# A state-space stage in another order, a later second bias and unread products in a mixture of experts, and scores ahead of transposes in a cross-attention stage

## The chip, the cores and the metric

The kernel is one program on one core of a Trainium2 chip. The metric is the device time of one execution, in microseconds (us). Five engines run side by side, each in the order of its own instruction list, and wait for each other on semaphores: PE (matrix products and transposes), DVE (vector work), ACT (activation functions), POOL (here: indirect DMAs, spreading and masking copies) and SP (DMA issue). PE's weight loads are listed apart, as PEld. PE's clock has two levels, 2.4 GHz (shown as a granted clock of 1.00) and 1.2 GHz (0.50).

## What is computed

A decoder of twelve residual stages, each `x = x + f(layernorm(x))`, on x of 8 sequences x 128 tokens x 256 channels in float32. Three stages matter here, the program's stages 8, 9 and 10:

```python
# stage 8: eight experts, the best two of each token (E=8, K=2, H=256, F=1024)
logits = xf @ gate_w + gate_b
top_val, top_idx = jax.lax.top_k(logits, K)
comb = jnp.einsum('tk,tke->et', softmax(top_val), onehot) * alpha[:, None]
for w1, b1, w2, b2, w in experts:
    out += (gelu(xf @ w1 + b1) @ w2 + b2) * w[:, None]

# stage 9: convolution of width 4, scan over time with 64 states, skip with D
x_conv = causal_depthwise_conv(x, conv_w, conv_b)
Bmat, Cmat, delta = split(x @ Wxproj.T);  delta = softplus(delta)
h[t] = exp(-exp(A_log) * delta[t]) * h[t-1] + delta[t] * Bmat[t] * (x_conv @ Winproj.T)[t]
out = (Cmat * h) @ Woutproj.T + D * x_conv

# stage 10: cross-attention over channels, 8 heads; q = normalised x, k = v = context
qk = einsum('bdm,bdn->bmn', qh, kh) * scale
ret = einsum('bmn,bcn->bcm', softmax(qk), vh)
```

## The kernel before

The whole activation x stays on the chip, tokens on the 128 partitions. The stages run one after the other; an engine enters a stage when DVE has raised `stage_done` at the end of the one before. The order on each engine is the order of the code, written out by hand; a stage has one function for each engine that works in it.

**Norm.** Every stage begins with the layer norm (`dve_norm`, `pe_norm`, `act_norm`; `pe_norm_rows` in stage 8): BN_STATS of x on DVE (L268), a few small steps on DVE from L282 on, a square root on ACT, the normalised rows on DVE (L302), 16 transposes on PE (L1517 in stage 8) and copies on ACT (L314). Where the stage before is listed in `takes_stats`, that stage has made the statistics itself. Stage 9 isn't listed, so stage 10 begins with 8 BN_STATS.

**Stage 8.** `pe_dispatch`: the routing logits (`pe_route`, L1097, 16 products of only 8 columns, in two passes each), then, after DVE has ranked the logits, prefix counts (L1522, L1524); after DVE has worked out places (`dve_places`), the lists of slots (L1530); after DVE has worked out the combination weights, their transposes into banks 1 and 2 (L1542). DVE copies those (L1734) and raises `coefs_copied`. Then `pe_bias` multiplies the weights with the second biases b2 (8 rows, L1548) into banks 3 to 6, and `dve_experts` adds them to x (L1755) before its loop. `pe_experts` runs over 23 tiles of 128 token slots: transposes of gathered rows (`turn`, L1558), the first layer (`upper`, L1572, 16 products), and the second layer of the tile before (`lower`, L1583, 8 products). The rows of a tile are gathered by an indirect DMA on POOL (L1779), issued when DVE has the slot rows (L1675), and SP loads the tile's first-layer weights. `upper(1)` waits for `bias_added`, since the bias stands in its banks. After the last tile the results come back from memory (SP, L1813) and DVE adds them to x (L1769).

**Stage 9.** DVE makes the convolution in `xc`: one multiplication (L2238) and three taps (L2243), each tap for both halves of the channels; then the skip part `dx` = D * xc (L2248). PE multiplies the normalised x with wB, wC and wD (L2302) into banks 0 and 1, 2 and 3, 4 and 5, and, when the convolution is done (`aux3_ready`), xc with wIn into banks 6 and 7 (L2308). DVE and ACT then take turns: softplus of delta (DVE L2254, L2255, L2257; ACT L2291, L2293; DVE L2259), the decay (ACT L2295), the input (DVE L2264, L2269), the scan (DVE L2274) and the product with C (DVE L2278). After that come the outputs, sequence by sequence in four banks in turn: PE multiplies with wOut (L2318) and adds the skip part by two products of `dx` with the identity (L2320), DVE adds the bank to x (L2282).

**Stage 10.** 32 units u of two heads each, four to a sequence. A unit goes from PE (scores, L918) to DVE (maxima, L700), ACT (exponentials, L987), PE (8 transposes, L689), DVE (one copy, L705) and PE again (`mix`, L930, once in two units). Scores have two buffers: `scores(u + 2)` needs the exponentials of u. In each turn of the loop of `pe_chan` the transposes of u are first and the scores of u + 2 second, and in `dve_chan` the copy of u first and the maxima of u + 2 second. Once a sequence there are also the transposed sums (PE L695), a reciprocal (DVE L714), and an output of three DVE instructions (L962, L964, L268).

## Time and profile before

| | |
|---|---|
| median of 3 runs | 2189.98 us (2186.18 to 2193.6) |
| the profiled execution | 2190.37 us, span of its profile 2188.2 us |
| PE busy | 1954.2 us, 89% of the span |
| DVE busy | 1097.8 us, 50% |
| ACT busy | 777.7 us, 36% |
| POOL busy | 459.8 us, 21% |
| granted PE clock, mean | 0.936 |
| stage 8 | about 1578.8 to 1806.9 us of the span |
| stage 9 | about 1806.9 to 1858.7 us |
| stage 10 | about 1858.7 to 1975 us |

The shares are means over twelve stages with different limits; the three stages above take 396 us together, 18% of the span. Times in rows of the timeline are us from the start of the span. A matrix product in float32 is recorded as two passes, so `x32` in a row of PE stands for 16 products; a transpose is one pass.

### The profile page before, as it was taken

The page shows a single profiled execution, that of the slowest core. Times are in us where ns is not written, and L with a number is a line of the kernel's source. Part 1 is how long each engine was busy: PE and PEld are TensorE (multiplying, and loading weights), DVE is VectorE, ACT ScalarE, POOL GpSimd, SP SyncE. Part 2 cuts the span into 40 slices and gives each one's busy share as a digit, 9 for nine tenths or more (in the row PEclk, how much of TensorE's full clock was granted, in tenths as well). Part 3 has the DMA queues.
Part 4 walks back from the last instruction along what each step waited for, and adds up shares of the span by engine and source line. Part 5 has one row for each costly group of instructions (what it writes and reads, how often), then busy time and mean ns, then how long its engine had stood idle before and what let it go on. Part 6 is the DMA issues. An engine that isn't in the chain of part 4 may idle for free.

```text
span 2188.2 us, 34357 instructions
## 1 busy us (share of the span) xinstructions
PE 1954.2 (89%) x11619; PEld 1541.0 (70%) x11629; DVE 1097.8 (50%) x2037; ACT 777.7 (36%) x2860; POOL 459.8 (21%) x502
## 2 busy tenths in 40 slices
PE   7999987987989976997999989999879976788998
PEld 6999975645665654555899879889769963555675
DVE  4444546765236756563666544444431125785444
ACT  2222225664126753222555522222213322562222
POOL 0111122123001101111344301101012210211773
PEclk9999998996999988998999999999869986798999
DMA  9000000000020000103000030000035536000333
GB/s 310 1 0 0 0 13 33 1 1 0 0 99 1 1 1 29 43 14 154 1 0 0 0 154 1 0 0 1 19 123 190 176 116 202 4 1 22 95 104 123
DMA packets 38327, 111.39 MB, mean 51 GB/s; under 512 B 7214, under 2 KB 20726, under 8 KB 32118
## 3 DMA queue, kind: packets, MB, share of 16 engines
q1 hardware_dynamic: 31494, 91.54, 12.1%
q0 software_dynamic: 6720, 18.36, 2.6%
q8 instruction: 69, 1.13, 0.2%
q14 instruction: 44, 0.36, 0.1%
HBM read 97.56 MB, written 12.32 MB: 50 GB/s over the span
## 4 chain that ended last, share of the span: by engine, by line
PE 78%; DVE 10%; issue 5%; ACT 4%; DMA 1%; POOL 1%; DVEq 0%; SPq 0%; ACTq 0%; POOLq 0%
PE bank L420 13%; PE bank L474 8%; PE bank L429 5%; PE bank L1419 5%; PE bank L465 4%; PE bank L1572 4%; PE bank L442 4%; PE bank L1583 4%; PE bank L689 3%; PE bank L1919 3%; PE bank L1323 3%; PE bank L1398 3%; PE bank L748 2%; ACT work L873 2%; PE bank L381 2%
## 5 line engine op out<-in xcount | busy, mean ns | idle before, releaser
L374 POOL TENSOR_TENSOR work<-work,small 128x512 f32<-128x512 f32 x98 | 102.0, 1041 | 638.7 <-DVE small L368 638.7
L420 PE MATMUL bank<-work,arena_a 128*128 128x256 f32 x1024 | 233.3, 381 | 2.4 <-issue 1.8
L420 PEld LDWEIGHTS bank<-work,arena_a 128*128 128x128 f32 x1024 | 195.4, 191 | 29.9 <-issue 2.1
L873 ACT ACTIVATE work<-bank,small 128x128 f32<-128x128 f32 x512 | 180.1, 382 | 69.7 <-DVE small L700 69.6
L602 ACT ACTIVATE work<-bank 128x512 f32<-128x512 f32 x96 | 57.3, 597 | 396.2 <-PE bank L465 396.2
L362 ACT ACTIVATE work<-bank,small 128x128 f32<-128x128 f32 x392 | 138.8, 366 | 161.8 <-DVE small L355 161.8
L689 PE MATMUL bank<-ident,work 128*128 128x128 f32 x768 | 109.6, 289 | 25.8 <-ACT work L873 11.5
L700 DVE TENSOR_REDUCE small<-bank 128x8 f32<-128x1024 f32 (+1 forms) x96 | 117.2, 1222 | 25.2 <-PE bank L748 22.6
L474 PE MATMUL bank<-arena_a,work 128*128 128x256 f32 x512 | 125.6, 389 | 1.4 <-ACT work L602 1.4
L689 PEld LDWEIGHTS bank<-ident,work 128*128 128x128 f32 x768 | 89.6, 148 | 50.7 <-ACT work L987 23.8
L429 PE MATMUL bank<-arena_a,work 128*128 128x256 f32 x512 | 121.1, 379 | 0.0
L1419 PE MATMUL bank<-xnT,arena_a 128*128 128x512 f32 x256 | 115.0, 593 | 0.6 <-ACT xnT L314 0.6
L327 PE MATMUL bank<-ident,work 128*128 128x128 f32 x144 | 33.3, 422 | 91.1 <-DVE work L302 91.1
L873 ACT ACTIVATION_READ_ACCUMULATOR work<-bank,small 128x1 f32 x512 | 113.3, 221 | 0.0
L465 PE MATMUL bank<-work 128*128 128x128 f32 x768 | 105.2, 280 | 6.1 <-issue 5.9
L352 DVE TENSOR_REDUCE small<-bank 128x4 f32<-128x512 f32 x98 | 67.3, 687 | 84.7 <-PE bank L442 77.3
L465 PEld LDWEIGHTS bank<-work 128*128 128x128 f32 x768 | 99.3, 194 | 13.7 <-issue 8.3
L705 DVE COPY arena_a<-bank 128x1024 f32<-128x1024 f32 x64 | 78.3, 1223 | 53.4 <-PE bank L689 51.5
L474 PEld LDWEIGHTS bank<-arena_a,work 128*128 128x128 f32 x512 | 93.3, 192 | 13.5 <-ACT work L602 1.9
L442 PE MATMUL bank<-work 128*128 128x128 f32 x768 | 101.5, 275 | 0.0
L442 PEld LDWEIGHTS bank<-work 128*128 128x128 f32 x768 | 98.8, 192 | 2.7
L429 PEld LDWEIGHTS bank<-arena_a,work 128*128 128x128 f32 x512 | 92.4, 190 | 10.0
(352 smaller groups left out, 3856.4 us busy)
## 6 DMA issues: line engine op xcount, KB each, us to landing
arena_a<-in_fc SPq DMA_DIRECT2D x23, 1028.0 KB, 5.0
arena_b<-in_fc SPq DMA_DIRECT2D x8, 1024.0 KB, 12.6
arena_a<-pairs SPq DMA_DIRECT2D x24, 256.0 KB, 5.3
arena_a<-in_w13e SPq DMA_DIRECT2D x4, 1408.0 KB
arena_a<-in_codes SPq DMA_DIRECT2D x8, 384.0 KB, 3.1
arena_a<-in_scales SPq DMA_DIRECT2D x8, 384.0 KB, 3.7
arena_b<-in_w2e SPq DMA_DIRECT2D x2, 1408.0 KB
arena_a<-in_wq SPq DMA_DIRECT2D x4, 512.0 KB, 10.6
```

What stands on the lines that cost most here:

```text
L362: last = act.activation(PR[:, r, cols], SC[r][:, cols], ACT.Exp, bias=smax[:, r, j:j + 1], scale=scale, accum_out=(sums[:, r, j:j + 1] if ...
L374: pool.tensor_tensor(probs, probs, rsum[:, r, 0:nh].unsqueeze(2).to_broadcast([P, nh, w]), ALU.mult).then_inc(probs_ready.sem, 1)
L420: last = pe.matmul(PJ[n][:, j * nt:(j + 1) * nt], w[:, k, h * P:(h + 1) * P], v[:, k, :], start=(k == 0), stop=(k == DC - 1))
L429: last = pe.matmul(PJ[2][:, t * nv:(t + 1) * nv], src[:, k, t * P:(t + 1) * P], c.wv[:, k, g * nv:(g + 1) * nv], start=(k == 0), stop=(k = ...
L442: last = pe.matmul(SC[g % 2][:, j * P:(j + 1) * P], q[:, j, :], kk[:, 0 if c.gqa else j, :], start=not c.causal, stop=True, skip_group_che ...
L465: mm = pe.matmul(ZP[:, j * P:(j + 1) * P], vals, PT[:, j, :], start=True, stop=True)
L474: mm = pe.matmul(OP[:, t * DM:(t + 1) * DM], ZS[:, part:part + P], c.wo[:, c.nh * g + j, :], start=(j == 0), stop=(j == c.nh - 1))
L689: last = pe.transpose(TPP[:, j * P:(j + 1) * P], ring(u, j), ident[:, :])
L700: dve.tensor_reduce(nmaxp[u % 2][:, 0:n], SCP[u % 2].rearrange("p (j t) -> p j t", j=n), AX, ALU.max, negate=True).then_inc(max_ready.sem, 1)
L873: last = act.activation(PRP[u % 2][:, j * P:(j + 1) * P], SCP[u % 2][:, j * P:(j + 1) * P], ACT.Exp, bias=nmaxp[u % 2][:, j:j + 1], scale=1.0,
L1419: last = pe.matmul(bank[:, :], c.up[r](g, f, k), xnT[:, k, h * 512:(h + 1) * 512], start=(k == 0), stop=(k == DC - 1))
L1572: last = pe.matmul(bank[:, (f % 4) * P:(f % 4 + 1) * P], w[:, k, f * P:(f + 1) * P], xdT[i % 2][:, k * P:(k + 1) * P], start=(k == 0), sto ...
```

## The change

Three stages are edited.

**Stage 8.** A helper `pe_keep_clock` issues products of 128 x 512 whose results nobody reads: 3 at the start of the stage ahead of the norm's transposes, 2 after the routing logits, 5 after the prefix counts, 3 after the slot lists. The transposes of the combination weights move from the end of the dispatch to behind `upper(0)`, into banks 5 and 6; DVE copies them behind its copy of tile 1's rows. `pe_bias` and its addition on DVE move from ahead of the expert loop to behind it, in banks 1 to 4; the wait for `bias_added` is dropped, and `lower(0)` and `lower(1)` wait for `coefs_copied`.

**Stage 9.** PE makes wD's products first. DVE does one tap, then its first softplus part, then the other two taps and `dx`. The skip part is turned by 16 transposes into banks of its own (4, 5, 0, 1) as soon as `dx` and those banks are ready, and DVE adds it to x in four additions of 512 columns. The products with wOut go two sequences to a bank (6, 7, 2, 3), each an only product; DVE adds a pair at a time and makes the BN_STATS of the pair at once. Stage 9 is listed in `takes_stats`, so stage 10 makes none.

**Stage 10.** In `pe_chan` the scores of u + 2 are ahead of the transposes of u, in `dve_chan` the maxima of u + 2 ahead of the copy of u.

```diff
-        takes_stats = (0, 1, 3, 6, 7, 8, 10)
+        takes_stats = (0, 1, 3, 6, 7, 8, 9, 10)
...
+        def pe_keep_clock(bank, n):
+            for _ in range(n):
+                pe.matmul(bank[:, :], ctxT[:, 0, 0:P], ctxT[:, 1, 0:512], start=True, stop=True, skip_group_check=True)
...
# pe_chan
-                pe_transposed(u, block)
                 if u + 2 < NU:
                     scores(u + 2)
+                pe_transposed(u, block)
...
# dve_chan
-                dve_copy_transposed(u, PTC)
                 if u + 2 < NU:
                     dve_maxima(u + 2, 4)
+                dve_copy_transposed(u, PTC)
...
# pe_dispatch
             pe_route(8, gatew8)
+            pe_keep_clock(psum[1], 2)
             pe.wait_ge(picked_ready, 1)
             pe_prefix(r8, psum[6], upper16, ones16).then_inc(prefix_ready, 1)
+            pe_keep_clock(psum[1], 5)
             pe.wait_ge(placed_ready, 1)
             pe_slot_lists(r8, psum[7]).then_inc(slots_ready, 1)
+            pe_keep_clock(psum[1], 3)
...
# pe_experts
                 upper(i)
                 if i == 0:
+                    pe_turn_coefs()
                     pe.wait_ge(loaded["fc2"], 16 * 8)
...
             lower(NT8 - 1, e)
+            pe_bias()
...
# dve_scan
+            tap(1)
+            dve.wait_ge(aux_ready.sem, aux_ready.at(1))
             for i in range(2):
                 half = slice(i * 512, (i + 1) * 512)
                 dve.tensor_scalar(sp_[:, half], psum[4 + i][0:64, :], 0.0, None, ALU.max).then_inc(dve_own, V.up())
...
             dve.tensor_tensor(sn_, sn_, sp_, ALU.subtract).then_inc(aux4_ready.sem, 1)
+            for d in (2, 3):
+                tap(d)
+                own()
+            dve.sem_inc(aux3_ready.sem, 1)
...
-            for b in range(B):
-                dve.wait_ge(out_ready.sem, out_ready.at(b + 1))
-                dve.tensor_tensor(x[:, b, :], x[:, b, :], psum[b % 4][:, 0:DM], ALU.add).then_inc(out_done.sem, 1)
+            for j in range(4):
+                if j % 2 == 0:
+                    dve.wait_ge(skip_turned, j // 2 + 1)
+                add_pair(j, skip_banks[j]).then_inc(dve_own, V.up())
+            own()
+            for j in range(4):
+                dve.wait_ge(out_ready.sem, out_ready.at(j + 1))
+                add_pair(j, scan_banks[j]).then_inc(out_done.sem, 1)
+                dve.wait_ge(out_done.sem, out_done.at(j + 1))
+                dve_stats(2 * j, 2)
...
# pe_scan
-            for n, w in enumerate((wB, wC, wD)):
+            for n, w in ((2, wD), (0, wB), (1, wC)):
...
+            pe.wait_ge(skip_scaled, 1)
+            skip(0)
+            skip(1).then_inc(skip_turned, 1)
+            pe.wait_ge(gates_used, 1)
+            skip(2)
+            skip(3).then_inc(skip_turned, 1)
+            for j in range(4):
+                pe.wait_ge(slice_ready.sem, slice_ready.at(j // 2 + 1))
+                for t in range(2):
+                    b = 2 * j + t
+                    last = pe.matmul(scan_banks[j][:, t * DM:(t + 1) * DM], hh_[:, b * P:(b + 1) * P], wOut, start=True,
+                                     stop=True, skip_group_check=True)
                 last.then_inc(out_ready.sem, 1)
```

The order of instructions on an engine follows this code. The first place is PE at the end of stage 8's dispatch; before:

```order
L1524 MATMUL bank<-work,arena_a 128x8
L1530 MATMUL bank<-work 128x46 x16
L1542 MATMUL bank<-ident,work 8x128 x8
L1548 MATMUL bank<-arena_a 128x256 x8
L1558 MATMUL bank<-ident,work 128x128 x4
L1572 MATMUL bank<-work,arena_a 128x128 x16
L1597 TENSOR_LOAD work
```

The same place on PE now, where L321 is the helper's product, L1552 the transposes of the weights, L1568 and L1580 the turn and the first layer:

```order
L1529 MATMUL bank<-work,arena_a 128x8
L321 MATMUL bank<-ctxT 128x512 x5
L1535 MATMUL bank<-work 128x46 x16
L321 MATMUL bank<-ctxT 128x512 x3
L1568 MATMUL bank<-ident,work 128x128 x4
L1580 MATMUL bank<-work,arena_a 128x128 x16
L1552 MATMUL bank<-ident,work 8x128 x8
L1608 TENSOR_LOAD work
```

The bias products (L1548) are gone from ahead of the first tile, and the weights' transposes stand behind its first layer.

The second place is DVE in the first half of stage 9, from the convolution to the end of the softplus; before:

```order
L2238 TENSOR_SCALAR work<-xnT,small 128x1024 x2
L2243 SCALAR_TENSOR_TENSOR work<-xnT,small,work 128x8x127 x2
L2243 SCALAR_TENSOR_TENSOR work<-xnT,small,work 128x8x126 x2
L2243 SCALAR_TENSOR_TENSOR work<-xnT,small,work 128x8x125 x2
L2248 TENSOR_SCALAR arena_b<-work,small 128x1024 x2
L2254 TENSOR_SCALAR work<-bank 64x512
L2255 TENSOR_SCALAR work<-bank 64x512
L2254 TENSOR_SCALAR work<-bank 64x512
L2255 TENSOR_SCALAR work<-bank 64x512
L2257 TENSOR_TENSOR work<-work 64x1024
L2259 TENSOR_TENSOR work<-work 64x1024
```

The same stretch of DVE now (L2258 is the tap, L2269, L2270 and L2272 the softplus part that ACT waits for, L2278 makes `dx`, L2281 needs ACT's result):

```order
L2262 TENSOR_SCALAR work<-xnT,small 128x1024 x2
L2258 SCALAR_TENSOR_TENSOR work<-xnT,small,work 128x8x127 x2
L2269 TENSOR_SCALAR work<-bank 64x512
L2270 TENSOR_SCALAR work<-bank 64x512
L2269 TENSOR_SCALAR work<-bank 64x512
L2270 TENSOR_SCALAR work<-bank 64x512
L2272 TENSOR_TENSOR work<-work 64x1024
L2258 SCALAR_TENSOR_TENSOR work<-xnT,small,work 128x8x126 x2
L2258 SCALAR_TENSOR_TENSOR work<-xnT,small,work 128x8x125 x2
L2278 TENSOR_SCALAR arena_b<-work,small 128x1024 x2
L2281 TENSOR_TENSOR work<-work 64x1024
```

Two taps and `dx` now stand between the instruction that ACT waits for and the one that waits for ACT.

The third place is PE in the steady part of stage 10, around a sequence's second `mix`; before:

```order
L918 MATMUL bank<-ctxn,work 128x256 x4
L689 MATMUL bank<-ident,work 128x128 x8
L918 MATMUL bank<-ctxn,work 128x256 x4
L930 MATMUL bank<-arena_b 32x256 x8
L695 MATMUL bank<-ident,work 128x128 x2
```

The same place on PE now (L923 scores, L694 transposes, L935 mix, L700 sums):

```order
L923 MATMUL bank<-ctxn,work 128x256 x4
L694 MATMUL bank<-ident,work 128x128 x8
L935 MATMUL bank<-arena_b 32x256 x8
L700 MATMUL bank<-ident,work 128x128 x2
L923 MATMUL bank<-ctxn,work 128x256 x4
```

The scores that stood between the transposes and the mix now stand ahead of the transposes.

## Rows read from the trace of the kernel before

**Rows 1.** The page's part 4: the chain that ended last, by engine.

```profile
PE 78%; DVE 10%; issue 5%; ACT 4%; DMA 1%; POOL 1%; DVEq 0%; SPq 0%; ACTq 0%; POOLq 0%
```

**Rows 2.** Busy time by stretch: engines (x instructions), then PE clock, DMA share, GB/s.

```profile
1578.80:1586.20 7.40, 3.65 (x16) 3.26 (x16) 4.76 (x21) 3.26 (x9) 0.00 (x0) 0.65 0.45 127
1586.20:1593.30 7.10, 7.00 (x32) 6.90 (x32) 0.03 (x1) 1.28 (x1) 0.00 (x0) 0.50 0.12 40
...
1612.10:1619.20 7.10, 7.10 (x16) 5.14 (x16) 0.00 (x0) 0.00 (x0) 0.00 (x0) 0.50 0.32 87
...
1625.40:1789.30 163.90, 163.90 (x1125) 153.07 (x1124) 16.40 (x43) 52.94 (x182) 40.27 (x41) 1.00 0.48 162
1809.50:1813.20 3.70, 3.65 (x16) 3.14 (x16) 2.48 (x7) 2.47 (x7) 0.00 (x0) 0.51 0.99 417
1813.20:1830.00 16.80, 13.98 (x33) 4.30 (x32) 13.91 (x15) 4.00 (x7) 0.00 (x0) 1.00 1.02 332
```

**Rows 3.** Timeline of stage 8's dispatch: start, duration, engine, line, [idle before <-releaser].

```profile
1597.28 0.24 PE L1522 MATMUL bank<-work,arena_a 128*128 128x72 bf16 x1 [4.05 <-DVE work L1700]
...
1604.87 0.79 PE L1530 MATMUL bank<-work 128*128 128x46 bf16 x16 [7.08 <-DVEq L1706]
...
1608.80 1.87 PE L1542 MATMUL bank<-ident,work 128*8 128x128 f32 x8 [3.14 <-DVE work L1731]
...
1609.22 0.95 POOL L1779 DMA_INDIRECT work<-rows,work  x1 [0.30 <-issue]
...
1612.10 7.19 PE L1548 MATMUL bank<-arena_a 8*128 8x256 f32 x16 [1.43 <-DVEq L1736]
...
1620.29 2.47 DVE L1755 TENSOR_TENSOR x<-x,bank 128x512 f32<-128x512 f32 x4
1620.42 6.20 PE L1572 MATMUL bank<-work,arena_a 128*128 128x128 f32 x32
```

**Rows 4.** DMA issues from 1607 to 1612 us: count, KB each, us to landing.

```profile
work<-rows,work POOLq DMA_INDIRECT x3, 5.8
```

**Rows 5.** Timeline of stage 8's end: last second layers, first addition of results.

```profile
1782.23 7.07 PE L1583 MATMUL bank<-arena_b,work 128*128 x32
...
1796.04 1.80 DVE L1769 SCALAR_TENSOR_TENSOR x<-arena_a,work,x 128x256 f32<-128x256 f32 x4 [6.27 <-DMA arena_a<-pairs]
```

**Rows 6.** Timeline of stage 9 and of stage 10's first statistics.

```profile
1815.51 7.42 DVE L2243 SCALAR_TENSOR_TENSOR work<-xnT,small,work 128x1016 f32<-128x1016 f32 x6
...
1824.43 0.68 DVE L2254 TENSOR_SCALAR work<-bank 64x512 f32<-64x512 f32 x1
...
1826.94 1.22 DVE L2257 TENSOR_TENSOR work<-work 64x1024 f32<-64x1024 f32 x1
...
1831.71 1.22 DVE L2259 TENSOR_TENSOR work<-work 64x1024 f32<-64x1024 f32 x1 [3.55 <-ACT work L2293]
...
1834.38 1.28 DVE L2269 TENSOR_TENSOR work<-work,bank 64x512 f32<-64x512 f32 x2
...
1838.03 1.28 DVE L2278 TENSOR_TENSOR work<-work,bank 64x512 f32<-64x512 f32 x2
...
1858.76 2.71 DVE L268 BATCH_NORM_STATS2 bn<-x  x8 [0.47 <-DVEq L2628]
1861.50 0.17 DVE L282 TENSOR_TENSOR stat<-bn 128x8 f32<-128x8 f32 x1
```

**Rows 7.** Groups by line, DVE, 1885.2 to 1968 us: busy, mean ns, idle before.

```profile
L705 DVE COPY arena_b<-bank 128x1024 f32<-128x1024 f32 x27 | 33.0, 1221 | 12.7 <-PE bank L689 12.0
```

**Rows 8.** Timeline of one sequence's turn in stage 10.

```profile
1889.73 0.44 PE L695 MATMUL bank<-ident,work 128*128 128x128 f32 x2
...
1900.10 1.23 DVE L705 COPY arena_b<-bank 128x1024 f32<-128x1024 f32 x1 [0.52 <-PE bank L689]
...
1902.05 0.44 PE L695 MATMUL bank<-ident,work 128*128 128x128 f32 x2
...
1903.40 1.23 DVE L705 COPY arena_b<-bank 128x1024 f32<-128x1024 f32 x1 [0.95 <-PE bank L689]
```

More of the change, by code:

```diff
@@ L1580, in lower @@
                     pe.wait_ge(lower_copied, i - 1)
+                else:
+                    pe.wait_ge(coefs_copied, 1)
                 for f in range(8):
@@ L1751, in dve_experts @@
             turned(0)
+            for i in range(NT8):
+                if i + 1 < NT8:
+                    turned(i + 1)
+                if i:
+                    lowered(i - 1)
+                else:
+                    dve_copy_coefs()
+            lowered(NT8 - 1)
             dve.wait_ge(bias_ready, 1)
@@ L2233, in dve_scan, with own @@
         def dve_scan():
+            def own():
+                dve.wait_ge(dve_own, V.now())
             dve.wait_ge(loaded["w9"], 16 * 9)
@@ L2236, in dve_scan, with tap @@
             xk = [xnT[:, k, :].rearrange("p (b t) -> p b t", b=B) for k in range(DC)]
+            def tap(d):
+                for k in range(DC):
+                    dve.scalar_tensor_tensor(xc[k][:, :, d:P], xk[k][:, :, 0:P - d], cw[:, k, 3 - d:4 - d],
+                                             xc[k][:, :, d:P], ALU.mult, ALU.add).then_inc(dve_own, V.up())
             for k in range(DC):
@@ L2255, in dve_scan @@
                 dve.tensor_scalar(sn_[:, half], psum[4 + i][0:64, :], 0.0, None, ALU.min).then_inc(dve_own, V.up())
-            dve.wait_ge(dve_own, V.now())
+            own()
             dve.tensor_tensor(sn_, sn_, sp_, ALU.subtract).then_inc(aux4_ready.sem, 1)
+            for d in (2, 3):
+                tap(d)
+                own()
+            dve.sem_inc(aux3_ready.sem, 1)
+            for k in range(DC):
+                last = dve.tensor_scalar(dx[:, k, :], xc[k].rearrange("p b t -> p (b t)"), dskip[:, k:k + 1], None, ALU.mult)
+            last.then_inc(skip_scaled, 1)
             dve.wait_ge(aux5_ready.sem, aux5_ready.at(1))
-            dve.tensor_tensor(dl_, dl_, sp_, ALU.add).then_inc(dve_own, V.up())
-            dve.wait_ge(dve_own, V.now())
-            dve.sem_inc(aux6_ready.sem, 1)
+            dve.tensor_tensor(dl_, dl_, sp_, ALU.add).then_inc(aux6_ready.sem, 1)
+            dve.wait_ge(aux6_ready.sem, aux6_ready.at(1))
+            dve.wait_ge(aux_ready.sem, aux_ready.at(2))
             for i in range(2):
                 half = slice(i * 512, (i + 1) * 512)
-                dve.tensor_tensor(bu_[:, half], dl_[:, half], psum[i][0:64, :], ALU.mult).then_inc(dve_own, V.up())
-            dve.wait_ge(dve_own, V.now())
+                last = dve.tensor_tensor(bu_[:, half], dl_[:, half], psum[i][0:64, :], ALU.mult)
+            last.then_inc(gates_used, 1)
+            dve.wait_ge(gates_used, 1)
             dve.wait_ge(aux2_ready.sem, aux2_ready.at(1))
@@ L2641, in _ @@
                     pe_slots_prepare()
+                if s == 8:
+                    pe_keep_clock(psum[1], 3)
                 if s in (8, 11):
```

66 lines of the change are left out of this document (25 added, 41 removed).

## The prediction

> **What bounds the kernel now.** I read the chain that ended last first: PE carries 78% of it, DVE 10% [rows 1]. That is a mean over twelve stages, so the three edited stages were then read one by one, with the table of stretches for the clock and the timeline for who waits.
>
> Stage 8 has two halves. In the dispatch PE and DVE take turns at the lower level of the clock: 7.00 us of routing products at 0.50 [rows 2], then a wait of 4.05 us for DVE's ranks, 7.08 us for DVE's places and 3.14 us for the weights [rows 3]. Then PE works through 7.19 us of bias products, also at 0.50 [rows 2, 3], and only then reaches the first tile, at 1620.42. The rest, 1625.4 to 1789.3, is PE without a gap at 1.00 [rows 2]; nothing that moves there counts unless PE gets less to do.
>
> Stage 9 is DVE's: from 1815.51 to 1839.31 (1838.03 + 1.28) it works nearly without a gap, but for 3.55 us in which ACT makes the softplus [rows 6]. Then it waits for PE's eight outputs until the statistics at 1858.76, 19.4 us later.
>
> In stage 10 a sequence takes 12.32 us (1889.73 to 1902.05). DVE waits in it 0.52 and 0.95 us for transposes [rows 8]; over the 83 us at the upper level these waits come to 12.0 us [rows 7].
>
> **Stage 8, the dispatch.** An unread product is two passes. 33 passes of 512 columns took 13.98 us at 1.00 [rows 2], so a pass is 0.42 us and a product 0.85 us, or 1.7 us at the lower level. Their cover: two products, 1.7 or 3.4 us, in the wait of 4.05; five, 4.2 or 8.5 us, in the wait of 7.08; three after the slot lists in front of a gather that lands some 9 us later; three at the start of the stage, 2.6 or 5.1 us, in a stretch in which PE idles 7.40 - 3.65 = 3.75 us [rows 2, 3]. So they cost nothing unless the clock is low all along; then the five hold the slot lists up by 8.5 - 7.1 = 1.4 us and the first three the norm by about 1.4.
>
> What they can give: PE clock was 0.65 on average in the first stretch, so it was at the upper level when the stage began and fell while PE idled [rows 2]. With products there the norm's 16 transposes would run at full speed (worth up to 1.0 us; DVE's rows feed them one by one) and the routing products too, 7.0 us down to 3.5. [...] Between 0 and -4.5 us I take **-3.0**.
>
> On this step a page speaks against the change. What the row shows: PE did nothing but 16 transposes from 1809.5 to 1813.2, at 0.51, and was at 1.00 from 1813.2 on [rows 2]; so transposes raised the clock. The Trainium skill, "TensorE: Matmul & The Clock Gate", section "Part 4: PE-mode transpose", says that the full clock doesn't engage for transposes, which don't count as busy in the same way. By that the norm's transposes would let the clock fall ahead of the routing products, and the -3.0 would be 0; the row is against it.
>
> **Stage 8, the bias.** The second of the two gathers that PE needs is issued at 1609.22 and lands 5.8 us later [rows 3, 4], at 1615.0. With the bias gone from ahead of it, the first tile starts about 1615.5, not 1620.42: -4.9 us. The eight transposes of the weights now stand between the first layers of tiles 0 and 1, where PE is the bound: 1.87 us at the lower level [rows 3], half at the upper; I take +1.4. DVE's copy of them lies beside the first layer of tile 1. Sum **-3.5** (-4.0 to -3.0). The clock at the first tile I leave as it is: PE idles some 5 us for the gather after the last unread products, so the tile starts low again, as before.
>
> At the end of the stage the last second layer ends at 1789.3 and the results arrive at 1796.04 [rows 5]. Between them now come 16 passes of the bias, 7.19 us at 0.50 [rows 2, 3], so 3.6 us at 1.00, and DVE's four additions, 2.47 us [rows 3]: 1789.3 + 3.6 + 2.5 = 1795.4, hidden with 0.6 us to spare. **0**; at the lower level it would end at 1799.0, +2.9.
>
> **Stage 9.** DVE's instructions stay the same up to the product with C, but two taps (two thirds of 7.42 us) and `dx` (1.5 us, from the taps' end at 1822.93 to 1824.43) now lie in ACT's 3.55 us [rows 6]. That wait goes, and the product with C ends at 1839.31 - 3.55 = 1835.76. Does anything else come late? wD's 8 passes, now the first, end about 8 x 0.42 = 3.4 us after the norm, at 1817; DVE wants them after one tap, at 1815.51 + 2.47 = 1818.0. The convolution ends at 1822.93 plus the softplus part that moved ahead of it (1824.43 to 1828.16, 3.73 us) = 1826.7; from then PE needs 8 passes for wIn, 3.4 us at 1.00 [rows 2], until 1830.3; DVE wants them at 1834.38 - 3.55 = 1830.8 [rows 6]. That fits by half a microsecond, but PE idles about 2.5 us between the passes of wB and wC and those of wIn, and at the lower level they take 6.7 us and come 2.6 us late. I take +0.9.
>
> After the product with C: four additions of the skip part, 2.47 us (the same shape as L1755 [rows 3]), to 1838.2; four pairs, 2.47 us again, with the 8 BN_STATS, 2.71 us [rows 6], and some 0.4 us of waits for its own results, to 1843.8; 0.5 us of stage change as before 1858.76. The first small step of stage 10's norm then stands at 1844.3 where it stood at 1861.50: -17.2. PE's part is beside it: 16 passes of 256 columns take at most 7.2 us (L1548's shape at 0.50 [rows 3]) from about 1835.2 on, as long as DVE's own way to the last pair; the 16 skip transposes at 0.23 us (3.65 / 16 [rows 2]) end before 1834 or, at the lower level, about 1837, ahead of the additions they feed. Sum **-16.3** (-17.2 to -13.5, with wIn and skip both at the lower level).
>
> **Stage 10.** After an exponential of unit u PE now makes scores u + 2 first, earlier by its transposes. But once a sequence the scores of the unit that follows stand behind a mix and the transposed sums, as they did, so the wait of 0.95 us comes back as a wait for scores; the one of 0.52 us goes, since DVE by then has maxima to work on and its copy finds its transposes ready. Seven sequences at the upper level: **-3.6**. Bounds: 0, and all 12.0 us of the waits [rows 7]. Nearer the lower one, since DVE's own work is 12.32 - 1.47 = 10.85 us of a sequence.
>
> **Sum.** -3.0 - 3.5 - 16.3 - 3.6 = -26.4 us. The profiled execution took 2190.37 us, 2.2 us more than its span; the median of the three runs, 2189.98, is the same within their spread. 2190.4 - 26.4 = **2164.0 us**.
>
> **The rivals.**
> 1. The clock stays low: the routing products gain nothing and wIn comes 2.6 us late. For it: the clock fell within 7.4 us of the stage's start, and in stage 9 PE has a pause that it didn't have; the page's rule on transposes gives the first half of it. Against: the rise after 1809.5. 2164.0 + 3.0 + 1.7 = 2168.7 us, and up to 2172 with the five products over their cover and the bias at the end uncovered. By the page's rule alone: 2167.0.
> 2. Stage 10 loses all its waits, as exponentials that end earlier feed every engine. For it: ACT is not the bound. Against: the mix and the sums in PE's order. 2164.0 - 8.4 = 2155.6 us.
> 3. The reorder of stage 10 does nothing, because DVE's order only swaps which instruction waits: 2167.6 us.
> 4. Slower: the expert loop starts low and stays low. A tile is 48 passes of the 1125 in 163.90 us, 7.0 us at 1.00 [rows 2], and 7.0 more at 0.50. The transposes of the weights, 8 columns wide, now stand between its first layers. From the fourth tile at the lower level on (26.4 / 7.0 = 3.8) the kernel would be slower than before; five give 2199 us. Against it: the first layer, 32 passes at 1620.42, was enough for the rise to 1.00 by 1625.4 [rows 2, 3].
>
> **How the numbers follow.** The forecast has 0.62, rival 1 0.20, rival 2 0.07, rival 3 0.08, rival 4 0.03. The range, 2155 to 2173 us, takes in rivals 1 to 3 and the terms' bounds together, but for the corners where all go one way; outside lie rival 4 and some of those corners. A measurement of this kernel can tell about 0.3% from no change, 6.6 us. All but rival 4 and a loss that no row shows are faster by more: faster 0.93, same 0.04, slower 0.03.
>
> **What would show it.** In the changed kernel's timeline: the routing products shorter than 7.0 us (else rival 1); the first tile about 8 us earlier; bias products after the last second layer, with the results' addition no later behind it; in stage 9 no wait for ACT ahead of the softplus's sum, and the 48.3 us from the end of the norm's transposes (1813.2) to 1861.50 become 32; in stage 10 a turn of 11.8 us and DVE's waits on scores, not transposes. It would be wrong if PE falls behind DVE at stage 9's outputs, or if a tile of the loop takes longer than 7.0 us.

## The result and the profile after

The changed kernel takes **2170.25 us** (median of 5 runs, 2162.2 to 2174.53) against 2189.98 us before: a ratio of 0.9907, 95% interval 0.988 to 0.9933. It is 19.7 us faster, where 26.4 us were forecast; the time lies within the forecast range. The profiled execution took 2170.25 us with a span of 2168.4 us, 19.8 us less than the span before. The chain that ended last still rests on PE, by a little more than before [rows 1]:

```profile
PE 80%; DVE 10%; issue 5%; ACT 3%; POOL 1%; DMA 1%; DVEq 0%; POOLq 0%; SPq 0%; ACTq 0%
```

The span tells little of the parts. So I cut both traces at one instruction that every stage with a norm has, the first small step of the norm on DVE (L282 before, L283 after), and took the length from one such step to the next. The second number is the time in which the granted PE clock was at its lower level (0.50). Differences are after minus before.

```
              before            after        difference   forecast
stages    length    low     length    low
0 and 1   487.06   28.7     490.72   35.4      +3.67         0
2 to 7   1082.6   107.8    1082.6   107.9       0.0          0
8         227.51   58.8     218.65   25.9      -8.86       -6.5
9          54.41   37.3      38.63   18.2     -15.78      -16.3
10        114.28   23.3     116.18   31.0      +1.90       -3.6
11        212.38   23.4     211.73   23.8      -0.65         0
sum                                            -19.7      -26.4
```

Stages 8 and 9 gave 1.8 us more than forecast, stage 10 lost 1.9 us where 3.6 us were to be gained, and 3.7 us were lost in stages 0 and 1, which the change doesn't touch.

**Stage 8.** PE's timeline of the changed kernel (start, duration, engine, line, shapes, [idle before <- what ended it]); it answers to [rows 3]. L321 is an unread product (two passes each), L1102 the routing, L1535 the slot lists, L1568 the turning of gathered rows, L1580 the first layer, L1552 the turning of the coefficients, L1593 the second layer:

```profile
1582.48 2.84 PE L321 MATMUL bank<-ctxT 128*128 128x512 f32 x6 [0.85 <-DVEq L2672]
...
1589.05 4.66 PE L1102 MATMUL bank<-arena_a,xnT 128*128 128x8 f32 x32 [0.64 <-ACT xnT L315]
1593.56 3.76 PE L321 MATMUL bank<-ctxT 128*128 128x512 f32 x4
1597.76 0.24 PE L1527 MATMUL bank<-work,arena_a 128*128 128x72 bf16 x1 [0.43 <-DVE work L1712]
...
1598.12 4.70 PE L321 MATMUL bank<-ctxT 128*128 128x512 f32 x10
1605.34 0.79 PE L1535 MATMUL bank<-work 128*128 128x46 bf16 x16 [2.53 <-DVEq L1718]
...
1615.85 0.69 PE L1568 MATMUL bank<-ident,work 128*128 128x128 f32 x2 [1.02 <-DMA work<-rows,work]
1616.34 4.99 PE L1580 MATMUL bank<-work,arena_a 128*128 128x128 f32 x32
1621.16 1.04 PE L1552 MATMUL bank<-ident,work 128*8 128x128 f32 x8
...
1625.82 3.62 PE L1593 MATMUL bank<-arena_b,work 128*128 x16
```

All times here are 3.67 us later than before, the loss of stages 0 and 1; so I count from the stage's first norm step, 1583.25 here and 1579.58 before. The slot lists stand at 22.1 us where they stood at 25.3 (1604.87): 3.2 us. Most of that is the routing, 4.66 us in place of 7.00 [rows 2]; the clock fell while it ran, as the granted clock of its stretch (0.78 of full) and the four passes of L321 behind it show (3.76 us, 0.94 us a pass; the ten later ones take 0.47). The first layer of the first tile starts at 33.1 us in place of 40.8: the gathered rows, and no longer the bias, end the wait before it. The first of the second layers (L1593) starts at 42.6 us where L1583 did at 50.7 (1630.26 in the trace of before).

The end of the stage answers to [rows 5]; L1558 is now the bias, L1776 its addition, L1783 the first addition of results:

```profile
1784.80 3.72 PE L1558 MATMUL bank<-arena_a 8*128 8x256 f32 x16
1788.56 2.48 DVE L1776 TENSOR_TENSOR x<-x,bank 128x512 f32<-128x512 f32 x4 [3.22 <-PE bank L1558]
1791.64 1.80 DVE L1783 SCALAR_TENSOR_TENSOR x<-arena_a,work,x 128x256 f32<-128x256 f32 x4 [0.61 <-DMA arena_a<-pairs]
```

The 16 passes ran at full speed, DVE waited 3.22 us for them, and their addition ended 0.61 us before the results landed, against 6.27 us of waiting for the results in [rows 5]. The bias is hidden by the 0.6 us that the prediction worked out.

**Stage 9.** PE and DVE, against [rows 6]; L2337 are the products with wD, wB and wC, L2269 the first half of the softplus, L2281 its sum, L2343 the products with wIn:

```profile
1804.35 3.68 PE L332 MATMUL bank<-ident,work 128*128 128x128 f32 x16 [15.83 <-DVE work L303]
1808.67 12.90 PE L2337 MATMUL bank<-xnT,arena_a 128*64 128x512 f32 x24 [0.64 <-ACT xnT L315]
...
1814.74 0.68 DVE L2269 TENSOR_SCALAR work<-bank 64x512 f32<-64x512 f32 x1 [1.96 <-PE bank L2337]
1824.79 1.21 DVE L2281 TENSOR_TENSOR work<-work 64x1024 f32<-64x1024 f32 x1
...
1823.41 3.65 PE L2343 MATMUL bank<-work,arena_a 128*64 128x512 f32 x8 [1.84 <-DVEq L2276]
```

The sum (L2281) waits for ACT no more; it did for 3.55 us. But DVE waits 1.96 us for the wD product: PE's clock was at 0.50 for the 16 transposes and stayed there for 5.5 us more, in which wD's passes ran, so that the 24 passes took 12.90 us (10.5 before). In [rows 2] it had risen right behind the same transposes. wIn came in time.

The larger part of the gain lies behind the product with C (L2301 now). Before, DVE waited for PE ahead of each of its eight additions (L2282: count, busy time, mean ns, waits), 15.6 us together; now its additions (L2305) and statistics follow each other with no wait for PE:

```profile
L2282 DVE TENSOR_TENSOR x<-x,bank 128x256 f32<-128x256 f32 x8 | 3.4, 422 | 15.6 <-PE bank L2320 15.6
```

```profile
1831.00 1.28 DVE L2301 TENSOR_TENSOR work<-work,bank 64x512 f32<-64x512 f32 x2
1832.20 3.19 DVE L2305 TENSOR_TENSOR x<-x,bank 128x512 f32<-128x512 f32 x5
...
1840.53 0.17 DVE L283 TENSOR_TENSOR stat<-bn 128x8 f32<-128x8 f32 x1 [0.23 <-DVEq L2672]
```

From the end of that product to stage 10's first small step it is 8.25 us where it was 22.19 (1839.31 to 1861.50), 13.9 of the 15.8 us. No run leaves this part out by itself; it is read from the two timelines. The stage as a whole is clear of what its traces differ by: 54.41 us in both traces of the code of before, 37.99 to 38.63 in six of the changed code.

**Stage 10.** The clock by stretch (us, then busy time of PE, PEld, DVE, ACT and POOL with instructions, granted PE clock, DMA share, GB/s), the first scores, the first two mixes (the clock rose in the second), the transposed sums of two sequences (L700), and DVE's groups over 75 us of the steady part, which answer to [rows 7, 8] (82.8 us there):

```profile
1843.90:1871.50 27.60, 24.47 (x120) 16.52 (x124) 16.15 (x19) 11.47 (x48) 5.05 (x16) 0.50 0.01 2
1871.50:1950.00 78.50, 70.27 (x638) 46.80 (x634) 68.41 (x79) 52.11 (x215) 15.35 (x59) 1.00 0.00 1
```

```profile
1843.96 2.38 PE L923 MATMUL bank<-ctxn,work 32*128 32x256 f32 x16 [7.20 <-issue]
...
1861.12 1.94 PE L935 MATMUL bank<-arena_b 128*32 128x256 f32 x16
...
1870.81 1.40 PE L935 MATMUL bank<-arena_b 128*32 128x256 f32 x16
1872.14 0.44 PE L700 MATMUL bank<-ident,work 128*128 128x128 f32 x2
...
1884.16 0.44 PE L700 MATMUL bank<-ident,work 128*128 128x128 f32 x2
```

```profile
L710 DVE COPY arena_b<-bank 128x1024 f32<-128x1024 f32 x25 | 30.5, 1220 | 1.4 <-PE bank L694 0.7
L705 DVE TENSOR_REDUCE small<-bank 128x4 f32<-128x1024 f32 x25 | 30.1, 1203 | 8.9 <-PE bank L923 8.9
```

A turn, which is the work of one sequence, takes 12.02 us in place of 12.32. The 12.0 us in which copies waited for transposes are nearly gone (0.7), but 8.9 us have come back as maxima that wait for scores. And the stage starts worse: its first 27.6 us ran at the lower level, although PE was busy for 24.5 of them; before, the clock rose 20.2 us after the first scores (1864.64 to 1884.8).

### The profile page after: what moved, and what is told of

It is laid out like the page before. It is cut to its first block, busy times and chain, and to the rows that moved or that the text cites. A ratio compares the mean times of both kernels' runs of the same rounds, so it can differ in the third digit from the quotient of the medians.

```text
span 2168.4 us, 34371 instructions
## 1 busy us (share of the span) xinstructions
PE 1961.7 (90%) x11639; PEld 1539.6 (71%) x11639; DVE 1097.1 (51%) x2037; ACT 775.9 (36%) x2860; POOL 458.8 (21%) x502
## 3 DMA queue, kind: packets, MB, share of 16 engines
q1 hardware_dynamic: 31494, 91.54, 12.3%
HBM read 97.56 MB, written 12.32 MB: 51 GB/s over the span
## 4 chain that ended last, share of the span: by engine, by line
PE 80%; DVE 10%; issue 5%; ACT 3%; POOL 1%; DMA 1%; DVEq 0%; POOLq 0%; SPq 0%; ACTq 0%
PE bank L425 13%; PE bank L479 8%; PE bank L434 6%; PE bank L1424 5%; PE bank L470 4%; PE bank L1580 4%; PE bank L447 4%; PE bank L1593 4%; PE bank L694 3%; PE bank L1933 3%; PE bank L1328 3%; PE bank L1403 3%; PE bank L753 2%; ACT work L878 2%; PE bank L386 2%
## 5 line engine op out<-in xcount | busy, mean ns | idle before, releaser
L694 PE MATMUL bank<-ident,work 128*128 128x128 f32 x768 | 109.9, 289 | 17.8 <-ACT work L878 11.4
L694 PEld LDWEIGHTS bank<-ident,work 128*128 128x128 f32 x768 | 89.4, 148 | 44.0 <-issue 25.7
L479 PEld LDWEIGHTS bank<-arena_a,work 128*128 128x128 f32 x512 | 94.4, 194 | 13.9 <-ACT work L607 2.0
L447 PEld LDWEIGHTS bank<-work 128*128 128x128 f32 x768 | 98.9, 192 | 2.7
```

Of the source, the lines that this page charges most:

```text
L447: last = pe.matmul(SC[g % 2][:, j * P:(j + 1) * P], q[:, j, :], kk[:, 0 if c.gqa else j, :], start=not c.causal, stop=True, skip_group_che ...
L479: mm = pe.matmul(OP[:, t * DM:(t + 1) * DM], ZS[:, part:part + P], c.wo[:, c.nh * g + j, :], start=(j == 0), stop=(j == c.nh - 1))
L694: last = pe.transpose(TPP[:, j * P:(j + 1) * P], ring(u, j), ident[:, :])
```

## The experiments

A kernel's total has an interval of some 0.2 to 0.3%, 3 to 6 us, so single parts are read from stage lengths, cut as above. How well these repeat is the first thing to know. The ratios are to the kernel before, run beside each.

**The changed kernel again.** No edit.

> The changed kernel itself once more, unaltered, for a second trace of it. Theory A (low time at the start of a stage differs from execution to execution of one program): the changed kernel's 3.7 us too much in the unedited stages 0 and 1 and the 31.0 us of low clock in stage 10 need not return; in the runs so far stages 0 and 1 together took 485 to 491 us over six kernels with the same code there. Theory B (a program has its own fixed pattern): stages 0 and 1 at 490.7 again and stage 10 at 116.2.

Measured: 2168.78 us (ratio 0.9904, 0.9874 to 0.9933). Stages 8 to 11 took 218.67, 38.62, 116.17 and 211.72 us, each within 0.02 us of the first trace, with 31.0 us of low clock in stage 10. The stretch of stage 10 (columns as above, granted PE clock 0.87 on the mean, as in the first trace):

```profile
1837.90:1954.10 116.20, 97.51 (x784) 64.61 (x784) 90.39 (x113) 66.95 (x268) 22.80 (x82) 0.87 0.02 5
```

Stages 0 and 1 took 488.3 us in place of 490.7. So both theories hold in their place: the first two stages differ from execution to execution (484.7 to 490.7 us over twelve traces with the same code there), while stages 8 to 11 repeated in the two executions of this program that were traced. The 3.7 us lost in stages 0 and 1 lie within their spread and are not shown to be the change's. The Trainium skill, "TensorE: Matmul & The Clock Gate", section "Part 1: The HAM clock gate", calls the number of slow products at a kernel's start run-variable; stages 0 and 1 agree with that (35.4 and 42.6 us of low clock in the two traces), stages 8 to 11 don't show it (98.9 us in both).

**Without the unread products.** In `pe_dispatch` and ahead of the norm:

```
             pe_route(8, gatew8)
-            pe_keep_clock(psum[1], 2)
...
-            pe_keep_clock(psum[1], 5)
...
-            pe_keep_clock(psum[1], 3)
...
-                if s == 8:
-                    pe_keep_clock(psum[1], 3)
```

> The changed kernel with all unread products of stage 8 left out (3 ahead of the norm, 2, 5 and 3 in the dispatch); the state-space stage, the late bias and the new order of stage 10 stay. The theory of the prediction, that these products hold TensorE at its upper level where the kernel before fell to the lower: the 32 routing products go from 4.66 us back to about 7.0, the granted clock is low through most of the dispatch, and stage 8 takes 2 to 4.5 us more than the changed kernel's 218.65. Rival, that the gain of stage 8 comes from the bias and the products buy nothing: stage 8 within 0.5 us of 218.65. Stages 9 to 11 are the same code and are a second look at how far the length of the low clock at the start of stage 10 varies by itself.

Measured: 2172.41 us (0.9909, 0.9893 to 0.9926). Stage 8 took 222.06 us, 3.4 more than with them; stages 9 to 11 were the same to 0.04 us. The rows:

```profile
1588.86 7.00 PE L1102 MATMUL bank<-arena_a,xnT 128*128 128x8 f32 x32 [0.64 <-ACT xnT L315]
...
1607.48 0.79 PE L1535 MATMUL bank<-work 128*128 128x46 bf16 x16 [7.08 <-DVEq L1715]
...
1618.57 5.01 PE L1577 MATMUL bank<-work,arena_a 128*128 128x128 f32 x32
```

The routing is back at 7.00 us and the slot lists stand at 25.3 us of the stage, as before the change. The theory holds: these products are worth 3.2 us in the dispatch. How much of that is left at the end of the stage depends on the clock in the first tile, as the next run shows.

**The bias in its old place**, the unread products kept:

```
             pe_slot_lists(r8, psum[7]).then_inc(slots_ready, 1)
             pe_keep_clock(psum[1], 3)
+            pe.wait_ge(coefs_ready, 1)
+            for b in range(B):
+                last = pe.transpose(psum[1 + b // 4][0:8, (b % 4) * P:(b % 4 + 1) * P], dense8[:, b, :], ident[:, :])
+            last.then_inc(coefs_turned, 1)
...
                     pe_dispatch()
+                    pe_bias()
                     pe_experts()
```

> The changed kernel with the second bias and the turning of its coefficients back in their old place, ahead of the first expert tile; the unread products stay. The prediction gave the move of the bias 3.5 us, worked out at the lower clock level. If that holds with the unread products too, stage 8 takes about 222 in place of 218.65. Rival, that with the clock held up the bias was already cheap in its old place, since it costs half at the upper level: stage 8 within 1.5 us of 218.65, and the products carry most of the stage's gain. A leave-out of the products alone gave back 3.41 of stage 8's 8.86 us; what the bias does not explain of the other 5.45 is an effect of both together.

Measured: 2166.78 us (0.9886, 0.9863 to 0.9908), stage 8 at 220.47 us. The bias (L1556) takes 4.33 us here, not 7.19, and the first tile follows it:

```profile
1609.91 4.33 PE L1556 MATMUL bank<-arena_a 8*128 8x256 f32 x16 [1.43 <-DVEq L1744]
...
1615.37 5.89 PE L1580 MATMUL bank<-work,arena_a 128*128 128x128 f32 x32
```

The first tile starts at 34.7 us of the stage against 33.1 in the changed kernel, in which PE had to wait until 32.6 for the gathered rows. So with the products kept, moving the bias gave 1.6 us there and 1.8 in the stage. Without the products it gave more: from the kernel before to the one above, 227.51 to 222.06, 5.45 us. The two edits shorten the same stretch: each alone gave 5.45 (bias) or 7.04 us (products, 227.51 to 220.47), both together 8.86.

One caution: with the changed kernel's code of stage 8 up to the bias, the stage took 218.65 to 218.67 us in three traces, 219.1 and 219.3 in two and 220.8 to 221.6 in three others. In these three the clock rose later in the first tile, at 39.1 us of the stage and not at 35.7 (the first layer took 6.41 us in one of them, not 4.99). In the kernel with the early bias it also rose at 39.0 us. Against traces with the same late rise its 220.47 us are no loss at all, so with the products kept the 1.8 us go with the earlier rise, and a gain from the bias' move itself isn't shown. In the same way the 3.4 us of the unread products shrink to 0.5 to 1.2 us where the rise is late.

**The taps in their old place**, all three and the skip scaling ahead of the softplus halves:

```
             tap(1)
+            own()
+            for d in (2, 3):
+                tap(d)
+                own()
+            dve.sem_inc(aux3_ready.sem, 1)
...
             dve.wait_ge(aux_ready.sem, aux_ready.at(1))
```

> The changed kernel with the taps of the state-space stage in their old place: all three taps and the skip scaling ahead of the softplus halves, everything else as changed. The theory of the prediction: ScalarE's exponentials and logarithms come later by the taps moved ahead of them, DVE waits for them again, as the kernel before did for 3.55 us, and the 1.96 us that DVE waits for the wD product in the changed kernel go away: stage 9 takes 1 to 3.5 us more than 38.63. Rival, that the gain of stage 9 comes from the products, the skip and the pairs alone, and the place of the taps is worth nothing: within 0.5 us of 38.63.

Measured: 2169.11 us (0.9901, 0.9883 to 0.9919); stage 9 at 40.29 us, 1.66 more than the changed kernel. DVE waits for ACT again:

```profile
1828.34 1.22 DVE L2282 TENSOR_TENSOR work<-work 64x1024 f32<-64x1024 f32 x1 [3.56 <-ACT work L2329]
```

3.56 us of waiting are back and the 1.96 us for wD are gone: +1.60 of the +1.66. The order of the taps removes the wait that the prediction said. That the 1.96 us went can't be put down to the order alone: the clock rose 6.4 us earlier in the stage than in the changed kernel and was up when wD's passes began.

**Unread products ahead of stage 9**, where wD was late:

```
             lower(NT8 - 1, e)
             pe_bias()
+            pe.wait_ge(back_loaded[3], 32)
+            pe_keep_clock(psum[0], 5)
...
+                if s == 9:
+                    pe_keep_clock(psum[0], 2)
```

> The changed kernel with seven unread products between the second bias and the transposes of stage 9 (five behind the bias once the last result has landed, two at the stage's entry). In the changed kernel the 24 products of wD, wB and wC took 12.90 us, most at the lower level, and DVE waited 1.96 us for the first eight. Theory, that this wait is the whole miss of the stage: with the clock up DVE's wait goes, the 24 products take near 10 us or less, and stage 9 takes 35.5 to 37 in place of 38.63. Rival: TensorE drops again before the products and nothing changes (38.6), or the unread products delay the transposes and the stage is longer by up to 2 us.

Measured: 2164.95 us (0.9893, 0.9861 to 0.9924); stage 9 at 37.49 us, a gain of 1.14 and less than expected. PE, and DVE's norm and first softplus half:

```profile
1793.73 9.32 PE L321 MATMUL bank<-ctxT 128*128 128x512 f32 x14 [8.63 <-DMA arena_a<-pairs]
1802.88 1.04 PE L332 MATMUL bank<-ident,work 128*128 128x128 f32 x8
...
1806.14 10.51 PE L2339 MATMUL bank<-xnT,arena_a 128*64 128x512 f32 x24 [0.64 <-ACT xnT L315]
```

```profile
1803.54 1.47 DVE L303 TENSOR_SCALAR work<-x,stat 128x256 f32 x4 [1.57 <-PE bank L332]
...
1810.16 0.68 DVE L2271 TENSOR_SCALAR work<-bank 64x512 f32<-64x512 f32 x1
```

The 24 passes take 10.51 us and the wait for wD is gone, so the low clock was its cause. But the unread products ran until 1803.05, past the moment at which the first normalised rows were there, and the norm's second half (L303) waits 1.57 us for a bank where it waited 0.23 in the changed kernel: 1.34 us of the 1.96 given back.

**The order of stage 10.** Two kernels, one that takes the new order out of the changed kernel and one that puts it alone into the kernel before. In the first (and the same on DVE, with `dve_copy_transposed` and `dve_maxima`):

```
+                pe_transposed(u, block)
                 if u + 2 < NU:
                     scores(u + 2)
-                pe_transposed(u, block)
```

> The changed kernel with the old order of stage 10 (turns and copies in front of the next scores and maxima). Of the turn both theories expect 12.32 us again in place of 12.02, seven turns, 2.1 us in the steady part. They differ on the start of the stage, where the changed kernel's clock was low for 31.0 us and the kernel before's for 23.3. Theory A, that the length of the low clock at the start of a stage varies from kernel to kernel with what ran before, and not with the order of stage 10: the low time is not bound to 23 and may as well be 31; then the stage takes about 118. Theory B, that scores and maxima in front of the turns thin out TensorE's work at the start and so delay the rise: about 23 us low, and the stage at 114.3.

> The kernel before with only the new order of stage 10. Both theories: a steady turn of 12.02 us in place of 12.32. Theory A (the order has nothing to do with the start): low time at the start of stage 10 like the kernel before's 23 us, the stage about 2 us shorter than 114.28, the whole about 2 us faster (within what a measurement of this kernel can tell). Theory B (the order delays the rise): 28 us low or more, the stage 1 to 3 us longer than 114.28, the whole the same or slower by up to 3 us. The prediction's own term, 0.52 us off each of seven turns, would give 110.7.

Measured: the old order in the changed kernel 2166.82 us (0.9892, 0.9876 to 0.9909), stage 10 at 114.70 us with 23.9 low; the new order alone 2190.29 us (1.0004, 0.9986 to 1.0021), stage 10 at 115.93 us with 30.8 low. In both pairs the new order came with 7 us more of low clock. That is theory B, but three other kernels have the new order and less: the kernel with the old taps about 23 us low in the stage's start, that with products ahead of stage 9 21.8, that with the early bias 22.8. The mixes of the kernel with the new order alone, and of the one with the old taps:

```profile
1879.25 1.94 PE L930 MATMUL bank<-arena_b 128*32 128x256 f32 x16
...
1888.93 1.44 PE L930 MATMUL bank<-arena_b 128*32 128x256 f32 x16
```

```profile
1864.84 1.94 PE L935 MATMUL bank<-arena_b 128*32 128x256 f32 x16
1866.70 1.35 PE L923 MATMUL bank<-ctxn,work 32*128 32x256 f32 x8
```

With the same order of instructions the clock rises only at the second mix in the first of these, and right behind the first mix, which stands 9.7 us earlier, in the other. So neither theory holds as put: the order doesn't fix the rise, and what decides between the first mix and the second stays open. Where the start is alike, the order gains: 112.97 and 112.42 us (24.2 and 21.8 us low in the stage) against 114.28 and 114.70 (23.3 and 23.9). The kernel with the early bias took 113.97, with 26.2.

**Unread products around the start of stage 10.**

```
                 last.then_inc(out_ready.sem, 1)
+            pe.wait_ge(out_done.sem, out_done.at(1))
+            pe_keep_clock(psum[4], 4)
...
+            pe_keep_clock(psum[4], 1)
             scores(0)
             scores(1)
+            pe_keep_clock(psum[4], 2)
```

> The changed kernel with seven unread products of 128 x 512 around the start of stage 10: four behind the last scan product of stage 9, one ahead of the first scores, two behind the second scores. Theory (the start of stage 10 costs because TensorE comes to it idle and so at its lower level, where a unit takes 3.9 us): the clock rises some 15 us earlier, low time in stage 10 goes from 31 to under 15 us, and the stage from 116.2 to 107 to 111. Rival, that the start is held by ScalarE and DVE (PE waits for the first exponentials in any case): low time falls, but the stage stays within 2 us of 116.2.

Measured: 2161.61 us (0.9869, 0.9845 to 0.9893); stage 10 at 107.25 us, 1.9 of them low. The start:

```profile
1834.97 5.54 PE L321 MATMUL bank<-ctxT 128*128 128x512 f32 x9
1840.44 1.16 PE L923 MATMUL bank<-ctxn,work 32*128 32x256 f32 x16
...
1844.95 1.13 PE L923 MATMUL bank<-ctxn,work 32*128 32x256 f32 x8 [1.44 <-ACT work L994]
```

The scores take 1.16 us for 16 passes where they took 2.38. The theory holds with 8.9 us: the stage's start is PE's, and slow because PE comes to it at its lower level. Against the kernels whose clock rose at the first mix (112.4 and 113.0 us) it is 5.2 to 5.7 us.

**All of these together, and the order with the clock up.** Five products ahead of stage 9 (none at its entry), seven around the start of stage 10, three ahead of the norm of stage 11; then the same with the old order of stage 10.

```
                 if s in (8, 11):
                     pe_keep_clock(psum[1], 3)
```

> The changed kernel with unread products of 128 x 512 where a stage's first work met a low clock: five behind the second bias (without the two at the entry of stage 9, which ran until after the norm wanted PE), seven around the start of stage 10 as before, three ahead of the norm of stage 11. Theory, that what is left of the miss is TensorE's level at the start of stages 9, 10 and 11: stage 9 at 36.5 to 37.5 (changed kernel 38.63), stage 10 at 107.3 (116.2), stage 11 at 208 to 210 (211.7), together 12 to 15 us less than the changed kernel, 2154 to 2158 us. Rival, that the clock gained in one stage is lost in the next: stage 9 at 38.6 or more, or stage 11 at 212, and a total no better than the 2161.6 us of the kernel with stage 10's products alone.

> The same with the old order of stage 10. With the clock up from the first scores the start of the stage no longer differs, and what is left between the two kernels is the price of the order alone. Theory, that the order is worth the 0.30 us per turn seen in the steady part: stage 10 takes 109 to 110 us in place of 107.3. Theory of the prediction (0.52 us per turn and more): 111. Rival, that the order is worth nothing of itself and the 0.30 us was the phase of the clock: 107.3 again.

Measured: **2154.74 us** (2153.91 to 2161.93; 0.9841, 0.9826 to 0.9855) and 2161.4 us (2156.08 to 2167.56; 0.987, 0.9854 to 0.9887). The first is faster than both kernels. Stage 9 took 37.54 us, stage 10 107.26 and stage 11 209.48, together 12.3 us less than in the changed kernel; stage 8, with its late rise, took 2.2 us more. Stage 11's part of the gain isn't shown to come from the products: without any it took from 208.56 to 212.61 us in the other traces. What of stage 9 wasn't gained is the wIn products, at the lower level this time, and DVE waits for them (with the same code of stage 9 the second kernel had them in 3.65 us, no such wait and a stage of 36.04):

```profile
1824.75 5.34 PE L2347 MATMUL bank<-work,arena_a 128*64 128x512 f32 x8 [2.16 <-DVEq L2280]
...
1830.20 1.28 DVE L2296 TENSOR_TENSOR work<-work,bank 64x512 f32<-64x512 f32 x2 [1.55 <-PE bank L2347]
```

With the old order stage 10 takes 108.98 us and a turn 12.32, so the order is worth 1.72 us of the stage. The totals differ by more, 6.7 us, but that isn't the order's: stages 8 to 11 come to 575.1 us in the trace with the new order and to 574.4 in the other. DVE's two groups, new order and old:

```profile
L710 DVE COPY arena_b<-bank 128x1024 f32<-128x1024 f32 x25 | 30.5, 1219 | 2.0 <-PE bank L694 1.2
L705 DVE TENSOR_REDUCE small<-bank 128x4 f32<-128x1024 f32 x23 | 27.6, 1200 | 7.3 <-PE bank L923 7.3
```

```profile
L710 DVE COPY arena_b<-bank 128x1024 f32<-128x1024 f32 x24 | 29.3, 1220 | 9.5 <-PE bank L694 8.8
L705 DVE TENSOR_REDUCE small<-bank 128x4 f32<-128x1024 f32 x23 | 27.9, 1214 | 0.0
```

8.8 us of waiting for transposes turn into 7.3 us for scores and 1.2 for transposes (over 72 us in each, in which the new order has 5.99 turns and the old 5.84). Counted over five whole turns, DVE waits 1.35 us a turn for PE in place of 1.59; with 0.06 us less of work that makes the 0.30.

## Why the prediction was right, and where not

**Stage 8, -6.5 forecast, -8.86 measured.** The dispatch gave 3.2 us for the 3.0 chosen between 0 and 4.5. The first tile starts 7.7 us earlier for the 7.9 forecast (3.0 + 4.9). Three small sizes were off, all to the good. The first tile's first layer, left as it was in the working, took 4.99 us and not 6.20. The coefficients' transposes cost 1.04 us, not 1.4. And the second result, which DVE had to wait for by 0.70 us, no longer came late. The first of these was luck: in the three later traces in which the clock rose late in the first tile, the stage took 220.8 to 221.6 us, a gain of 6.0 to 6.7 and close to the forecast. The split into two independent terms was wrong in itself: either edit alone gave most of it (5.45 and 7.04 us).

**The bias at the end, 0 forecast.** Hidden with 0.6 us to spare, as worked out.

**Stage 9, -16.3 forecast, -15.78 measured.** Right in the whole, with two errors that partly offset each other. The stretch from the end of the norm's transposes to stage 10's first small step was to be 32 us and is 32.5 (1808.03 to 1840.53). The outputs fell into place as worked out: PE kept ahead of DVE. wIn was given +0.9 for a low clock; it came at full speed. wD was given nothing, with its eight passes at 0.42 us from 1813.2 on; it came 1.96 us late. The step that failed is that the clock would rise behind the 16 transposes since it had done so in [rows 2]: in the changed kernel it rose 5.5 us behind them. One row of one trace was no ground for a rule. The opposite rule doesn't hold either. The kernel with products around stage 10 has the changed kernel's code up to here; PE had been idle for 15.77 us ahead of its transposes, as in the changed kernel (15.83), and yet the clock was up right behind them, so that the 24 passes took 10.51 us:

```profile
1800.54 3.58 PE L332 MATMUL bank<-ident,work 128*128 128x128 f32 x16 [15.77 <-DVE work L303]
1804.76 10.51 PE L2339 MATMUL bank<-xnT,arena_a 128*64 128x512 f32 x24 [0.64 <-ACT xnT L315]
```

The Trainium skill, "TensorE: Matmul & The Clock Gate", section "Part 4: PE-mode transpose", says that the full clock doesn't engage for transposes. The row before and these rows speak against it, the changed kernel's agree with it; what decides stays open. In this kernel, and in the one with the early bias, wIn then came late (5.34 us for its 8 passes), as the +0.9 had allowed for, and stage 9 took 37.99 and 38.09 us, a gain of 16.4 and 16.3.

**Stage 10, -3.6 forecast, +1.90 measured.** This is the step that failed, twice. The term for a turn was mis-sized: 0.30 us and not 0.52. The copies hardly wait any more, but more returns as waits for scores than the 0.95 us that the prediction let return: 1.22 us a turn, and 0.13 for transposes, of 1.59; with the clock up the order is worth 1.72 us in all. And the stage's start had no term at all. The sum took only the seven sequences at the upper level, while the 20 us at the lower level in front of them were taken as given. They became 27.6, because the clock rose at the second mix and not behind the first, and that cost what the turns gained and 1.9 us more: with about 23 us of low clock the same code takes 112.4 to 113.0 us. The forecast even priced this kind of loss elsewhere (rival 4, a loop that starts low and stays low), but in stage 8, where it didn't come. Rival 2 is out, since the waits didn't all go. Rival 3 came nearer than the forecast, with 2167.6 us against 2164.0, and its reason, that the order only swaps which instruction waits, is most of what the rows of DVE show; but the order is not worth nothing.

**Rival 1** was in part what happened, in another place: its 2168.7 us lie close to the measured 2170.25, but its terms don't hold. The routing gained its 2.3 us and wIn wasn't late. Its upper end is mis-added: 2168.7 with 1.4 for the five products and 2.9 for the bias is 2173.0, not 2172. (In the same way 1826.7 + 3.4 in stage 9 is 1830.1, not 1830.3.)

**The rest, +3.7 us**, is stages 0 and 1 of one profiled execution, within their spread from trace to trace. Without it the same trace would have come to some 2166.6 us, 2.6 above the forecast. That it comes so near is in part luck: the 5.5 us missed in stage 10 were made up to 2.4 by stage 8, most of it by the early rise, and to 0.65 by stage 11, which the change doesn't touch.

## What to carry to other kernels

Ask of every stage at which clock level PE enters it, and price the stretch until the rise on its own: here a rise that came one mix later cost more than the better order gave in the rest of the stage. Unread products pay where PE idles ahead of PE-bound work, if they end where the first input arrives (in stage 9 some ran over it and cost 1.34 us, and where the clock had fallen again by wIn, that cost 1.55). Two edits that shorten the same wait are not worth their sum; measure each with and without the other, and compare stages in which the clock rose at the same place.

## What was unexpected of the hardware

PE ran at its lower level for 27.6 us with 24.47 us of it busy, with products of 32 rows and transposes, and rose only in or right behind a mix, the first in some programs and the second in others. The lengths of stages 8 to 11 repeated to 0.02 us in the two traced executions of one program, though stages 0 and 1 ahead of them differed by 2.4 us. Between programs they differ where the code is the same: stage 8, unaltered, took from 218.65 to 221.55 us. And behind the same 16 transposes, after the same idle stretch, the clock was up at once in one program and 5.5 us later in another.
